# Two graph convolutions: gathered tiles copied into fixed lines, products at fixed places, sums added one by one

**Profiler page.** The page is one execution under the profiler, slowest core; times in us unless marked ns, Lnnn a source line. Parts: engine busy times, 40 slices in busy tenths (PEclk is TensorE's granted clock), DMA queues, the critical chain, the costliest instruction groups (busy, mean ns, idle before and its releaser), DMA issues. The chain is left out here.

```text
span 5633.1 us, 48169 instructions
## 1 busy us (share of the span) xinstructions
PE 2894.1 (51%) x12639; PEld 2200.2 (39%) x12639; DVE 2117.6 (38%) x3794; ACT 979.9 (17%) x2015; POOL 2598.4 (46%) x2731
## 2 busy tenths in 40 slices
PE   3223333333233333345487996554564655456898
PEld 3222222223122222334375443444444444445665
DVE  6412121223121121235442443544454545446344
ACT  1101000101010000113242221211121212113322
POOL 4566666664666666644302223444454544443000
PEclk9655555555555555665698997666676766666899
DMA  2321111111111111121333544332232323332000
GB/s 82 79 56 46 46 45 47 45 46 55 45 45 46 47 45 47 45 68 60 99 106 107 187 187 151 85 85 82 83 99 82 99 79 88 83 86 64 24 20 20
DMA packets 200817, 409.81 MB, mean 73 GB/s; under 512 B 51763, under 2 KB 125123, under 8 KB 193636
## 3 DMA queue, kind: packets, MB, share of 16 engines
q0 software_dynamic: 102016, 246.46, 16.2%
q1 hardware_dynamic: 84868, 153.14, 7.9%
q10 hardware_dynamic: 13664, 6.91, 0.5%
HBM read 305.56 MB, written 104.44 MB: 73 GB/s over the span
## 5 line engine op out<-in xcount | busy, mean ns | idle before, releaser
L640 POOL DMA_INDIRECT ring<-t_gcn,idx x1564 | 1475.4, 943 | 857.3 <-issue 459.9
L697 PE MATMUL psum<-ring,big 128*128 x3328 | 776.7, 390 | 1568.2 <-issue 949.1
L697 PEld LDWEIGHTS psum<-ring,big 128*128 128x128 f32 x3328 | 636.6, 275 | 1708.4 <-issue 1706.0
L1521 POOL DMA_INDIRECT xs_ring<-t_msg,idx x832 | 802.3, 964 | 965.0 <-PE psum L1644 578.8
L719 DVE TENSOR_TENSOR big<-big,psum 128x1024 f32 x208 | 253.5, 1219 | 1806.1 <-remote 1167.4
L667 ACT COPY psum<-zero_sum 128x1024 f32<-128x1024 f32 x208 | 211.0, 1015 | 2111.7 <-DVE big L719 1427.3
L1644 PE MATMUL psum<-xs_ring,a_hot 128*128 128x264 f32 x1456 | 436.4, 464 | 0.0
L1644 PEld LDWEIGHTS psum<-xs_ring,a_hot 128*128 128x128 f32 x1456 | 349.7, 240 | 84.7
L1409 PE MATMUL psum<-big,a_xnt 128*128 128x512 f32 x784 | 359.3, 602 | 15.3 <-ACT a_xnt L1381 14.8
L1314 POOL DMA_INDIRECT a_back<-t_y,m_addr x98 | 98.7, 1007 | 464.9 <-POOLq L1118 280.3
L217 DVE TENSOR_TENSOR big<-dloc,psum 128x1024 f32<-128x1024 f32 x208 | 252.2, 1213 | 6.4 <-PEq L622 3.8
(11 more groups left out here) (407 smaller groups left out, 4453.9 us busy)
## 6 DMA issues: line engine op xcount, KB each, us to landing
t_msg<-a_rows SPq DMA_DIRECT2D x49, 1056.0 KB, 3.9
a_near<-t_near SPq DMA_DIRECT2D x52, 512.0 KB
ring<-t_gcn,idx POOLq DMA_INDIRECT x1564
m_xin<-t_tok SPq DMA_DIRECT2D x105, 128.0 KB, 2.1
t_y<-m_yb SPq DMA_DIRECT2D x105, 128.0 KB, 2.0
xs_ring<-t_msg,idx POOLq DMA_INDIRECT x832
xs_ring<-in_x SPq DMA_DIRECT2D x7, 896.0 KB, 11.1
t_xs<-xs_ring SPq DMA_DIRECT2D x7, 896.0 KB, 6.4
```

The source lines that it names most:

```text
L640: g.indirect_dma_start(out=ring[:, p % HALF_RING * 8 + j, :], out_offset=None, in_=t_gcn[conv], in_offset=bass.IndirectOffsetOnAxis(ap=idx ...
L697: m = t.matmul(sums(q)[:, to[j], :], hot[q % 2][:, j, :], ring[:, at[j], :], start=False, stop=j == 7, skip_group_check=True)
L1521: g.indirect_dma_start(out=ring[:, slot, :, :].rearrange("p h c -> p (h c)"), out_offset=None, in_=t_msg, in_offset=bass.IndirectOffsetOnA ...
```

**Starting point.**

| what | before |
|---|---|
| device time, median of 3 runs | 5634.88 us (5631.36 to 5727.82) |
| time of the profiled execution | 5634.88 us |
| its span | 5633.1 us |
| PE busy | 2894.1 us (51%) |
| DVE busy | 2117.6 us (38%) |
| ACT busy | 979.9 us (17%) |
| POOL busy | 2598.4 us (46%) |
| mean granted TensorE clock | 0.691 |

**Computes.**

```python
def gcn_conv(x, W, b, src, dst, num_nodes):
    h = x @ W
    s = concatenate([src, loop]); d = concatenate([dst, loop])
    deg = segment_sum(ones_like(d), d, num_segments=num_nodes)
    dinv = where(deg > 0, rsqrt(deg), 0.0)
    msg = h[s] * (dinv[s] * dinv[d])[:, None]
    return segment_sum(msg, d, num_segments=num_nodes) + b

x = gcn_conv(node_features, W1, b1, src, dst, NUM_NODES)   # 256 -> 128
x = relu(x)
x = gcn_conv(x, W2, b2, src, dst, NUM_NODES)               # 128 -> 256
```

**Patch.** ACT no longer clears the sums. It reads the ring's places from registers and copies the 8 tiles of a group into one of three lines with fixed addresses, and counts the steps in a new semaphore, `s_moved`, for which POOL now waits. PE multiplies from the lines into fixed places of PSUM and reads no registers. DVE adds the 8 results one by one, each to the node tile that a register names and each after the one before. The extra 7 zero tiles behind the accumulator fall away.

```diff
@@ -43,6 +43,7 @@
 HALF_RING = 9
 RING = 8 * HALF_RING
 GROUP = 8
+LINES = 3
 PAD_DST = 1 << 20
 ROW = D + HEADS
 GT = 7
@@ -475,11 +474,9 @@
                     for g in range(NG):
                         n = slice(g * GT, (g + 1) * GT)
                         v.tensor_tensor(acc[:, n, :], acc[:, n, :], dinv[:, n].unsqueeze(2).to_broadcast([P, GT, HID]), ALU.mult).then_inc(s_wide.sem, 1)
-                    v.memset(zero_sum[:], 0.0).then_inc(c.sem, c.up())
                     v.memset(freed[:, 0:HALF_RING - 1], 0).then_inc(c.sem, c.up())
                     v.tensor_copy(freed[:, HALF_RING - 1:HALVES], krow[:, 0:(HALVES - HALF_RING + 1) * 8].rearrange(
                         "p (h s) -> p h s", s=8)[:, :, 0]).then_inc(c.sem, c.up())
-                    v.memset(big[:, NT * HID:(NT + GROUP - 1) * HID], 0.0).then_inc(c.sem, c.up())
                     v.wait_ge(s_act.sem, s_act.base + SCH)
                     v.tensor_scalar(past[:], slot[:], 911.0, None, ALU.mult).then_inc(c.sem, c.up())
                     v.tensor_scalar(fetch[:], slot[:].rearrange("p (q s) -> p q s", s=GROUP)[:, :, GROUP - 1], 3, None,
@@ -621,6 +618,7 @@
 
                 with nc.Block() as b, ExitStack() as cv:
                     ring = sb(f"ring{conv}", [P, RING, HID], F32, cv)
+                    line = [sb(f"line{conv}_{k}", [P, GROUP, HID], F32, cv) for k in range(LINES)]
 
                     def sums(q):
                         bank = 2 * (q % 2)
@@ -634,7 +632,7 @@
                             if p >= HALF_RING:
                                 g.load([freed_to], freed[0:1, p:p + 1])
                                 g.reg_alu(freed_at, freed_to, 0, ALU.max)
-                                g.wait_ge(s_used.sem, s_used.base + g.snap(freed_at, min_val=0, max_val=STEPS))
+                                g.wait_ge(s_moved.sem, s_moved.base + g.snap(freed_at, min_val=0, max_val=STEPS))
                                 g.nop(nofuse=True)
                             for j in range(min(8, ET - 8 * p)):
                                 g.indirect_dma_start(out=ring[:, p % HALF_RING * 8 + j, :], out_offset=None, in_=t_gcn[conv],
@@ -662,15 +660,27 @@
                         if conv == 0:
                             a.copy(ps[4][:, 0:D], b2[:]).then_inc(s_act.sem, 1)
                         for q in range(2 * TURNS):
-                            if q >= 2:
-                                a.wait_ge(s_added.sem, s_added.base + q - 1)
-                            a.copy(sums(q), zero_sum[:, 0:1].unsqueeze(2).to_broadcast([P, GROUP, HID])).then_inc(s_clear.sem, 1)
+                            half_of = a.alloc_register(f"half{conv}_{q}")
+                            half_at = a.alloc_register(f"half_at{conv}_{q}")
+                            slot_of = [a.alloc_register(f"slot{conv}_{q}_{j}") for j in range(GROUP)]
+                            a.load([half_of], fetch[0:1, q:q + 1])
+                            a.reg_alu(half_at, half_of, 0, ALU.max)
+                            landed = a.snap(half_at, donate=True, min_val=0, max_val=HALVES - 1)
+                            a.load(slot_of, slot[0:1, q * GROUP:(q + 1) * GROUP])
+                            at = [a.snap(r, donate=True, min_val=0, max_val=RING - 1) for r in slot_of]
+                            if q >= LINES:
+                                a.wait_ge(s_used.sem, s_used.base + GROUP * (q - LINES + 1))
+                            a.wait_ge(s_c.sem, s_c.base + landed + 1)
+                            for j in range(GROUP):
+                                m = a.copy(line[q % LINES][:, j, :], ring[:, at[j], :])
+                            m.then_inc(s_moved.sem, GROUP)
                             if conv == 0:
                                 if q < HEADS:
                                     a.dma_start(t_same8[:, :, q, :], t_same.rearrange("(b j) e -> b j e", j=SBS)).then_inc(s_same.sem, 16)
-                                if q >= HALVES + 2:
-                                    store(q - 2)
+                                if q >= HALVES + 3:
+                                    store(q - 3)
                         if conv == 0:
+                            store(2 * TURNS - 3)
                             store(2 * TURNS - 2)
                             store(2 * TURNS - 1)
                             a.wait_ge(s_same.sem, s_same.base + 16 * HEADS)
@@ -678,29 +688,17 @@
 
                     @b.tensor
                     def _(t):
-                        slot_of = [t.alloc_register(f"slot{conv}_{j}") for j in range(8)]
-                        past_of = [t.alloc_register(f"past{conv}_{j}") for j in range(8)]
-                        half_of = t.alloc_register(f"half{conv}")
-                        half_at = t.alloc_register(f"half_at{conv}")
                         for q in range(2 * TURNS):
-                            t.load(slot_of, slot[0:1, q * 8:q * 8 + 8])
-                            t.load(past_of, past[0:1, q * 8:q * 8 + 8])
-                            at = [t.snap(r, min_val=0, max_val=RING - 1) for r in slot_of]
-                            to = [t.snap(r, min_val=0, max_val=GROUP - 1) for r in past_of]
-                            t.load([half_of], fetch[0:1, q:q + 1])
-                            t.reg_alu(half_at, half_of, 0, ALU.max)
-                            landed = t.snap(half_at, min_val=0, max_val=HALVES - 1)
-                            t.wait_ge(s_clear.sem, s_clear.base + q + 1)
                             t.wait_ge(s_hot.sem, s_hot.base + q + 1)
-                            t.wait_ge(s_c.sem, s_c.base + landed + 1)
-                            for j in range(8):
-                                m = t.matmul(sums(q)[:, to[j], :], hot[q % 2][:, j, :], ring[:, at[j], :],
-                                             start=False, stop=j == 7, skip_group_check=True)
+                            if q >= 2:
+                                t.wait_ge(s_added.sem, s_added.base + GROUP * (q - 1))
+                            t.wait_ge(s_moved.sem, s_moved.base + GROUP * (q + 1))
+                            for j in range(GROUP):
+                                m = t.matmul(sums(q)[:, j, :], hot[q % 2][:, j, :], line[q % LINES][:, j, :], start=True, stop=True)
                             m.then_inc(s_used.sem, 8)
 
                     @b.vector
                     def _(v):
-                        first_of = v.alloc_register(f"first{conv}")
                         build_hot(v, hot[0][:], 0, ps[7][:, 0:P]).then_inc(s_hot.sem, 1)
                         for q in range(2 * TURNS):
                             if q + 1 < 2 * TURNS:
@@ -711,17 +709,19 @@
                                 v.wait_ge(s_act.sem, s_act.base + 1)
                                 v.tensor_tensor(xs[:], xs[:], ps[4][:, 0:D].unsqueeze(1).to_broadcast([P, NT, D]), ALU.add).then_inc(s_dve.sem, 1)
                                 v.wait_ge(s_dve.sem, s_dve.base + 1)
-                            v.load([first_of], nrow[0:1, q * 8:q * 8 + 1])
-                            nodes_at = wide_acc[:, bass.ds(v.snap(first_of, min_val=0, max_val=NT - 1), GROUP), :]
+                            node_of = [v.alloc_register(f"node{conv}_{q}_{j}") for j in range(GROUP)]
+                            v.load(node_of, nrow[0:1, q * GROUP:(q + 1) * GROUP])
                             v.wait_ge(s_used.sem, s_used.base + q * 8 + 8)
-                            if q:
-                                v.wait_ge(s_added.sem, s_added.base + q)
-                            v.tensor_tensor(nodes_at, nodes_at, sums(q), ALU.add).then_inc(s_added.sem, 1)
+                            for j in range(GROUP):
+                                node = acc[:, v.snap(node_of[j], donate=True, min_val=0, max_val=NT - 1), :]
+                                if q + j:
+                                    v.wait_ge(s_added.sem, s_added.base + GROUP * q + j)
+                                v.tensor_tensor(node, node, sums(q)[:, j, :], ALU.add).then_inc(s_added.sem, 1)
                             if conv == 0 and q >= HALVES:
                                 n = slice(ended_by(q - 1), ended_by(q))
                                 wide = [P, n.stop - n.start, HID]
                                 dv = dinv[:, n].unsqueeze(2).to_broadcast(wide)
-                                v.wait_ge(s_added.sem, s_added.base + q + 1)
+                                v.wait_ge(s_added.sem, s_added.base + GROUP * (q + 1))
                                 v.tensor_tensor(acc[:, n, :], acc[:, n, :], dv, ALU.mult).then_inc(s_a.sem, 1)
                                 v.wait_ge(s_a.sem, s_a.base + q - HALVES + 1)
                                 v.tensor_tensor(acc[:, n, :], acc[:, n, :], b1[:].unsqueeze(1).to_broadcast(wide), ALU.add).then_inc(s_b.sem, 1)
```

More of the change, by code:

```diff
@@ L189, in gnn_ffn_kernel @@
         s_used = sig("s_used")
-        s_clear = sig("s_clear")
+        s_moved = sig("s_moved")
         s_hot = sig("s_hot")
@@ L199, in _ @@
```

(10 more changed lines are left out.)

**After the run.** Slower: a run takes 3.6% more time than it did.

| what | after |
|---|---|
| device time, median of 12 runs | 5843.66 us (5777.83 to 5859.75); the kernel before beside it 5670.56 us (5616.69 to 5729.87) |
| time of the profiled execution | 5777.83 us |
| its span | 5776.0 us |
| PE busy | 2775.5 us (48%) |
| DVE busy | 2333.8 us (40%) |

The kernel became slower: the ratio of the times is 1.036, with a 95% interval of 1.031 to 1.041.

The account below looks back on a forecast made before the run. The prediction took GpSimd's gathers (1935 us needed of 2294.7) to set the end once register work left PE; of 360 us waiting about 120 stay, so 5635 - 240 = 5395 us, or 5410 with some stalls, between 5330 and 5620.

Parts of the forecast that it names:

- PE's register work, not its arithmetic, paces a group: In both convolutions, PE's register-addressed products set a group's pace: one waits 2.03 us for issue, 2.8 us together, in slow stretches.
- About 360 us is waiting for free ring places, and the drain: GpSimd's gathers run 2294.7 us but need 1935; the rest is ring waits and the drain between the convolutions.
- the sum's term of 240 us given back: Time saved in the convolutions' gathers: of 360 us, about 120 stay for drain, stores and remaining waits; 5635 - 240 = 5395.
- frees the ring directly: ScalarE, in the convolutions, loses the 1015 ns clear and itself hands ring places back to GpSimd; no separate size given.
- The costs of the moved work: Per group: ScalarE's eight copies with nine loads 6 to 7 us; VectorE's adds, one-hot build and register loads about 7.
- The strongest other way: ScalarE or VectorE pays 1.4 us per register-addressed operation; a group takes about 12.5 us, kernel near 5950; slower 0.16.
- hide under the gathers: ScalarE's and VectorE's group work, up to about 7 us each, fits under 9.3 us of GpSimd gathers, which set the end.

**Why the forecast failed.**

The forecast was 5410 us, faster than the 5635 us of the kernel before, and the kernel became 3.6% slower (2.5% between the two profiled executions).

The main cause, shown: GpSimd's gathers fill the ring and stop some 60 times, and a stop ends only when PE's "group done" semaphore arrives, a median of 4.2 to 4.4 us after the last gather, in both kernels. Before the change GpSimd waited for that semaphore and gathered again 0.74 us after it. After the change, ACT waits for the same semaphore, copies eight tiles, and only then frees places, and GpSimd gathers again 2.62 us after the semaphore. That is 1.88 us x 60 = 113 us of the 147.5 us by which the last product of the convolutions came later; groups left over after the last gather of each convolution cost 47 us more, and other small differences go the other way. When GpSimd alone was made to wait for PE's semaphore again, with all else of the change kept, that last product came 114 us earlier, and the ratio to the kernel before fell from 1.036 to 1.013 (1.003 to 1.024); with eight more copies per group it came 101 us later, and the ratio rose to 1.049 (1.041 to 1.058). The eight adds have a second part: with seven of them left out, the last product came 100 us earlier and the ratio was 1.011 (1.001 to 1.021), with 45 stops instead of 61. This bounds their part from above, since one add of 0.29 us is less work than the wide add of 1.22 us before the change. The two parts overlap and do not add up; no run took both away, so how they share the loss is not shown.

Point by point:

- "PE's register work, not its arithmetic, paces a group" is the step that failed, and all the gain hung on it. The crawl of PE at 2.8 us a product was real, but it was PE's sequencer taking some 0.7 us for many of its register instructions while gathers ran (126 of 575 took over 600 ns in one stretch). With all but the first 72 gathers of each convolution taken out of the kernel before, none of 1577 did, a group took 4.94 us instead of 11, and the kernel took 4341 us. Taking the instructions off PE left what held it: in the changed kernel, with no register read on PE, it is its signals that come late, by 21 to 25 us in the stops at 1010 and 1047 us.
- "About 360 us is waiting for free ring places, and the drain" was right in size (357 us of pauses over 1 us) and wrong in what ends them. Such a wait ends with a signal from PE, not with work that could be moved. So the sum's term of 240 us given back failed: the pauses grew to 484 us.
- That ScalarE "frees the ring directly" had the sign wrong. The copies need a free line, a line is freed by PE's signal, and so the copies came to stand behind the signal and ahead of the gather. At a stop the ring has stood full for some 4 us before the signal; what counts there is how soon after the signal the release comes.
- The costs of the moved work were overrated: a group's eight copies with their loads took 1.87 us (6 to 7 were allowed), DVE's group 4.34 us (7 were allowed). The strongest other way that was named, a slower kernel because each register-addressed operation takes 1.4 us, did not occur either: an add comes 0.43 us after the one before. The side of the outcome matched it, the mechanism did not.
- That both engines "hide under the gathers" held for their busy time, which is under the 9.3 us that a group's gathers take, and was beside the point: work off the busy path still lay in the one stretch where everything waited.

What stays open is why PE's sequencer and its signals lag while gathers run. That the gathers cause it is shown (without them 200 of 208 signals come within 0.5 us); whether it is GpSimd's work on them or their transfers is not, since both were taken out together. That the signals wait for the end of the stream is read from where they arrive and was not tried by itself. In the changed kernel 110 of the 127 signals that were over 3 us late came in a stop of over 4 us, but 12 came while gathers ran at their pace of 1.25 us; in the kernel before 19 of 81 did. With a memset after every gather, 50 of 53 breaks of 1.0 to 2.7 us let no late signal by. And the wait after the last gather grows with the gathers in a row: 3.0 us after 16, 4.2 after 24, 5.5 after 32, and 11.2 to 11.6 after the 72 that the kernels without the other gathers still had. From the first gather of a row to the signal that comes to about 1.4 us a gather (24 x 1.25 - 0.3 + 4.2 = 33.9 us for 24, 72 x 1.25 - 0.3 + 11.4 = 101.1 us for 72). It looks as if something behind the gathers took 1.4 us for each, where GpSimd starts one every 1.25, and PE's signals came when it was done; what that is, no run shows. More than three lines, which would let the copies run further ahead of PE's signal, were not tried.

**What to carry to other kernels.**

Before taking work off an engine that looks held by its own issue, see whether its slow stretches coincide with another engine's stream, and take that stream out once: if the same instructions then run quickly, it is the stream that slows them, and moving them can leave the loop as slow, as it did here. In a loop that stops and restarts, list what lies between the event that ends a stop and the restart; a copy of 1.7 us there costs its time at every stop, however idle its engine is. An intermediate buffer does not free its source of a late signal when its own places come free by that same signal, as those of the three lines did here.

**What the runs showed of the hardware.**

- While GpSimd gathered without a break (one gather of 128 rows every 1.25 us), PE's sequencer took some 0.70 us for many register instructions (126 of 575) that without the gathers took 0.03 to 0.18 us (a load 0.3 to 0.6 us), and its semaphore increments arrived late, in the stops read here 21 to 29 us after the recorded end of the product that carried them. DVE's register instructions took at most 0.07 us throughout; ACT's slowed to 0.7 us at times in the first fill of the ring.
- In the changed kernel the increments by ACT's copies and DVE's adds arrived 0.01 us (median) after the end of the instruction, while 123 of 191 of PE's arrived over 5 us after.
- Two increments of PE that had been held, of groups whose products ended 2.7 us apart, arrived 0.16 us apart (1046.68 and 1046.84 us in the changed kernel).
- The time from the last gather to the held signal had a median of 3.0 us after 16 gathers in a row, 4.2 after 24 and 5.5 after 32 in both kernels, and was 11.2 to 11.6 us after 72.
- The Trainium skill's page "Perfetto Trace Analysis", section "Summary: the profiler window per engine type", says that the end of a TensorE instruction in the profile is an estimate and that the way of its semaphore is not in it. The traces here agree, and show how much that can hide: 29 us in one stop of the kernel before.
- Loading eight registers from SBUF took 0.55 us on ACT and 0.60 us on DVE, one register 0.28 to 0.31 us.
